# A four-layer graph kernel written out turn by turn, in place of a loop on the engines

## The chip, the cores and the metric

The kernel runs on one core of a Trainium2 chip. The metric is the device time of one execution in microseconds (us); lower is better. The times shown are medians of several executions.

## The reference

The input is 64 graphs of 128 nodes with 384 features, `x` (64, 128, 384), and their adjacency matrices `adj` (64, 128, 128). Four layers follow one another, and each is a residual block with a layer norm:

```
x = layernorm(x + L0(x, adj))   # 2 rounds: masked scores through two weights, exp, weighted sum, norm, relu
x = layernorm(x + L1(x, adj))   # attention of 12 heads with 2*adj as bias
x = layernorm(x + L2(x, adj))   # 2 rounds: h h^T, softmax * adj, split in upper, diagonal and lower part, norm, relu
x = layernorm(x + L3(x, adj))   # attention of 12 heads with adj as bias
```

All graphs are independent of each other. The result is `x` in float32, in the shape of the input.

## The kernel before

The 64 graphs are worked on as 32 pairs. Products with weights run as three products of 16-bit halves (`w_hi`, `w_lo`, and the halves of the activations), which is why most matmuls of L569 come in threes. All weights stay in SBUF.

The order of the work is written by hand. The table `WALK` lists 227 steps, such as `--L1:S2` or `--L1:X1.lo`. A step belongs to a layer (L0 to L3), and its dashes tell how many turns it lies back: in turn k a step with n dashes works on pair k - n. So one **turn** does a bit of up to five pairs, and the pairs pass through the layers as in a pipeline. 32 pairs and at most 4 turns back (`MOST_BACK`) make 36 turns (`TURNS`). Each engine goes through the same walk and issues those steps that are its own: SP the transfers, PE the matmuls, ACT and DVE the work that reads PSUM, POOL small work in SBUF. The engines are tied to each other by semaphores that count: `Counter.until` (L188) works out from the walk what a semaphore stands at when a step of a pair has been done, and the waiting engine waits for this count.

Turns 0 to 5 (`LOOP_START` is 6) and 32 to 35 are written out. The 26 turns 6 to 31 are a loop on each engine, `Fori(LOOP_START, PAIRS - LOOP_TURNS + 1, LOOP_TURNS)`, of 13 iterations with two turns each (`LOOP_TURNS` is 2). In the loop the engine keeps the turn in a register `reg`. The count that a step waits for is then no constant: `Counter.value` returns

```
return count if turn.reg is None else turn.reg * self.per_turn() + count
```

so that the engine works the count out in registers ahead of each wait. `linked` in the block of VectorE does the same for `vector_link`, by which DVE waits for its own earlier instructions, 32 times a turn (`VECTOR_LINKS`). `Turn.index` gives SP the place in DRAM, also from the register.

Lines that the text speaks of: the loops stand at L551 (SP), L775 (PE), L919 (ACT), L1240 (DVE) and L1336 (POOL). The loop's first step for DVE is `--L1:X1.lo` (L1186, `pt_lo<-ps,pt_hi`), and for PE `--L1:S2` (L738, `ps<-stack_k,stack_q`). PE waits there for DVE to have read the PSUM tile that S2 is to fill, which is X1.lo's or a later reader's (`tile_free`, L618); after it come the transposes of L3's input (L600). The last steps of a turn on PE are those of `L0:H0` (L569, `w_hi` and `w_lo` with `L_ht`). L712 is a transpose of L2's step X0 or X1.

Of the kernel before, what the change touches and what calls it, by code (L numbers as in the profile page):

```python
# [31 lines left out]
PAIRS = NG // 2  # L32
# [57 lines left out]
}  # L90
LAST_READ["L3"] = LAST_READ["L1"]

VECTOR_LINKS = 32


WALK = """
# [34 lines left out]
MOST_BACK = max(back for _, back, _ in ORDER)  # L131
WHERE = {(kind, step): (n, back) for n, (kind, back, step) in enumerate(ORDER)}

LOOP_TURNS = 2
LOOP_START = 1 + MOST_BACK + (PAIRS - 1 - MOST_BACK) % LOOP_TURNS
TURNS = PAIRS + MOST_BACK


class Turn:


    def __init__(self, k, reg=None):
        self.k, self.reg = k, reg

    def before(self, n=1):
        return Turn(self.k - n, self.reg)

    def from_on(self, k):

        return self.reg is not None or self.k >= k  # L150

    def index(self):

        return self.k if self.reg is None else self.reg + self.k


def last_before(kind, step, turn, job):
# [21 lines left out]
class Counter:  # L179
# [2 lines left out]
        self.places = [(kind, event, WHERE[(kind, step)][0], WHERE[(kind, step)][1], amount)  # L182
                       for kind, listed in events.items() for event, step, amount in listed]

    def per_turn(self):
        return sum(amount for *_, amount in self.places)

    def until(self, kind, event, turn):  # L188

        place, back = [(p, b) for k, e, p, b, _ in self.places if (k, e) == (kind, event)][0]  # L190
        total = 0
        for _, _, other, other_back, amount in self.places:
            pairs = turn.k + back - other_back + (other <= place)
            total += amount * (pairs if turn.reg is not None else min(max(pairs, 0), PAIRS))
        return total

    def value(self, count, turn):
        return count if turn.reg is None else turn.reg * self.per_turn() + count


class Signal(Counter):
# [3 lines left out]
        self.sem = sem  # L205

    def at(self, kind, event, turn):
        return self.value(self.until(kind, event, turn), turn)


class Tiles:
# [16 lines left out]
    def user_before(self, kind, job, turn):  # L228

        users = self.users[PLACE[(kind, job)]]  # L230
        n = [(k, j) for _, _, k, j in users].index((kind, job))
        for m in range(n - 1, n - 1 - (MOST_BACK + 2) * len(users), -1):
            _, back, other, other_job = users[m % len(users)]
            pair = turn.before(back - users[n][1] - m // len(users))
            if turn.reg is not None or 0 <= pair.k < PAIRS:
                return other, other_job, pair
        return None


def graph_stack_kernel(nc, x, adj, adj_t, weights_t, vectors, out):  # L240
    ctx = ExitStack()
    with ctx:
# [3 lines left out]
        def sem(name):  # L246
            return ctx.enter_context(nc.semaphore(name))
# [109 lines left out]
        ps = Tiles(sem("ps_full"), {"V": sem("ps_read_vector"), "S": sem("ps_read_scalar")}, psum)  # L357
# [56 lines left out]
        def filled(kind, job, turn, *readers):  # L414


            counts = [ps.full.until(kind, job, turn)]
            counts += [ps.full.until(k, j, t) for k, j, t in readers if t.from_on(0)]
            return ps.full.sem, ps.full.value(max(counts), turn)

        def steps_of(turn):

            walk = []
            for kind, back, step in ORDER:
                if turn.reg is not None or 0 <= turn.k - back < PAIRS:
                    job, _, part = step.partition(".")
                    walk.append((kind, job, part, Turn(turn.k - back, turn.reg)))
            return with_weights(walk, turn.k) if turn.reg is None and turn.k < 2 else walk

        def with_weights(walk, k):  # L430

            mixed = []

            def take_up_to(n):
                while weights_mixed["n"] < min(n, len(WEIGHTS)):
                    mixed.append(("W", str(weights_mixed["n"]), "", None))
                    weights_mixed["n"] += 1

            if k == 0:
                weights_mixed["n"] = 0  # L440
            for step in walk:
                kind, job, part, _ = step
                if kind == "L0" and job in FIRST_WEIGHT and not part:
                    take_up_to(FIRST_WEIGHT[job] + 1)
                elif kind == "L0" and (job, part) == ("I", "hi"):
                    take_up_to(1)
                elif kind != "L0" and part != "load" and job != "load":
                    take_up_to(len(WEIGHTS))
                mixed.append(step)
                if kind == "L0" and part and part not in ("add", "adj", "root"):  # L450
                    take_up_to(weights_mixed["n"] + 1)
            return mixed

        weights_mixed = {"n": 0}
        links = {"n": 0}
# [4 lines left out]
        def _(sp):  # L460
# [22 lines left out]
            def do(kind, job, part, turn):  # L483
                if kind == "W":
                    n = int(job)
# [7 lines left out]
                        load_params([n for n in rows if n not in L0_ROWS], [n for n in cols if n not in L0_COLS],  # L493
                                    params_loaded)
                    return
                pair = turn.index()
                if kind == "L0" and job in ("load", "edges") and not turn.from_on(1):
                    return
                if (kind, job) == ("L0", "load"):
# [25 lines left out]
                elif part in ("stack_hi", "stack_lo"):  # L525

                    n = "QK".index(job)
# [17 lines left out]
                    sp.wait_ge(a_norm["L3"].sem, a_norm["L3"].at("L3", "x", turn))  # L545
                    sp.dma_start(out_pairs[pair], x3[:, :, :]).then_inc(x3_stored.sem, 16)

            for n in range(LOOP_START):
                for step in steps_of(Turn(n)):
                    do(*step)  # L550
            with sp.Fori(LOOP_START, PAIRS - LOOP_TURNS + 1, LOOP_TURNS) as reg:  # L551
                for n in range(LOOP_TURNS):
                    for step in steps_of(Turn(n, reg)):
                        do(*step)
            for n in range(PAIRS, TURNS):
                for step in steps_of(Turn(n)):
                    do(*step)

# [4 lines left out]
        def _(pe):  # L563
# [45 lines left out]
            def tile_free(kind, job, turn, *sources):  # L609


                before = ps.user_before(kind, job, turn)
                jobs = [before] * (before is not None) + [(kind, source, turn) for source in sources]
                for e in "VS":
                    counts = [ps.read_by[e].until(k, j, t) for k, j, t in jobs
                              if LAST_READ[k][j][0] == e]
                    if counts:
                        pe.wait_ge(ps.read_by[e].sem, ps.read_by[e].value(max(counts), turn))  # L618

            def do(kind, job, part, turn):  # L620
                if kind == "W" or part or job not in JOBS[kind]:
# [147 lines left out]
                elif job == "Y":  # L769
                    row_projection(tile, f"{kind}_o", (t_hi, t_lo), full, turn)  # L770

            for n in range(LOOP_START):
                for step in steps_of(Turn(n)):
                    do(*step)
            with pe.Fori(LOOP_START, PAIRS - LOOP_TURNS + 1, LOOP_TURNS) as reg:  # L775
                for n in range(LOOP_TURNS):
                    for step in steps_of(Turn(n, reg)):
                        do(*step)
            for n in range(PAIRS, TURNS):
                for step in steps_of(Turn(n)):  # L780
                    do(*step)

# [2 lines left out]
        def _(act):  # L785
# [127 lines left out]
                        act.wait_ge(g_resid["L2"].sem, g_resid["L2"].at("L2", "x", turn.before()))  # L913
                    normalise(x_in[kind], a_small[kind], x_out[kind], a_norm[kind])

            for n in range(LOOP_START):
                for step in steps_of(Turn(n)):
                    do(*step)
            with act.Fori(LOOP_START, PAIRS - LOOP_TURNS + 1, LOOP_TURNS) as reg:  # L919
                for n in range(LOOP_TURNS):  # L920
                    for step in steps_of(Turn(n, reg)):
                        do(*step)
            for n in range(PAIRS, TURNS):
                for step in steps_of(Turn(n)):
                    do(*step)

# [2 lines left out]
        def _(dve):  # L929
            def linked(turn):  # L930

                links["n"] += 1
                if turn.reg is None:
                    return links["n"]
                return turn.reg * VECTOR_LINKS + (links["n"] - LOOP_START * VECTOR_LINKS)

            dve.memset(G["L0"]["h_l"][:, :, :], 1.0).then_inc(ones_ready, 1)
            dve.memset(v_hi[:, :, :, :], 1.0).then_inc(ones_ready, 1)
# [294 lines left out]
                    dve.tensor_scalar(a_small[kind][:, 22:24], variances(a_small[kind]), 1e-5, None, ALU.add)\  # L1233
                       .then_inc(a_var[kind].sem, 1)

            for n in range(LOOP_START):
                for step in steps_of(Turn(n)):
                    do(*step)
            before_loop = links["n"]
            with dve.Fori(LOOP_START, PAIRS - LOOP_TURNS + 1, LOOP_TURNS) as reg:  # L1240
                for n in range(LOOP_TURNS):
                    for step in steps_of(Turn(n, reg)):
                        do(*step)
            assert links["n"] - before_loop == LOOP_TURNS * VECTOR_LINKS, links["n"] - before_loop
            links["n"] = before_loop + (PAIRS - LOOP_START) * VECTOR_LINKS
            for n in range(PAIRS, TURNS):
                for step in steps_of(Turn(n)):
                    do(*step)

# [2 lines left out]
        def _(pool):  # L1252
# [77 lines left out]
                    pool.tensor_tensor(x_in[kind][:, :, :], x_in[kind][:, :, :], both_graphs(rows[f"{kind}_bo"]),  # L1330
                                       ALU.add).then_inc(a_xb[kind].sem, 1)

            for n in range(LOOP_START):
                for step in steps_of(Turn(n)):
                    do(*step)
            with pool.Fori(LOOP_START, PAIRS - LOOP_TURNS + 1, LOOP_TURNS) as reg:  # L1336
                for n in range(LOOP_TURNS):
                    for step in steps_of(Turn(n, reg)):
                        do(*step)
            for n in range(PAIRS, TURNS):  # L1340
                for step in steps_of(Turn(n)):
                    do(*step)

# [43 lines left out]
```

## Time and profile before

| what | value |
|---|---|
| median of 3 runs | 3234.02 us (3233.38 to 3238.06) |
| the profiled execution's own time | 3234.49 us |
| its span in the trace | 3232.8 us |
| PE busy (matmuls) | 2984.8 us, 92% of the span |
| weight loads, DVE, ACT, POOL busy | 70%, 77%, 51%, 21% |
| mean granted TensorE clock | 0.969 of full speed |
| instructions | 74418 |

Times in the trace count from the start of the span. A turn takes a little under 100 us. PE issues 856 matmuls in each full turn (27392 by 32 pairs), so a stretch that begins and ends at the same matmul of two neighbouring turns is exactly one turn long. Here the cut lies at a matmul of `L0:H0`, a few matmuls ahead of the turn's end on PE, and the turns named below are cut there. An instruction of a sequencer (a register operation, a branch, a wait) isn't counted as busy time of its engine.

### The profile page before, as it was taken

What the parts mean: (1) busy time and instruction counts of PE and PEld (TensorE: products, weight loads), DVE (VectorE), ACT (ScalarE), POOL (GpSimd) and SP (SyncE); (2) the same over time, 40 slices, a digit from 0 to 9 for tenths busy, and PEclk for the clock granted to TensorE, in tenths of its full rate; (3) what the DMA queues carried; (4) which work ended last, traced back from release to release, by engine and by line L of the source; (5) the groups of instructions that cost most, each with busy time, mean ns of one, the idle gap of its engine ahead of it and who ended that gap; (6) DMA issues with size and microseconds to landing.
All of it is one profiled execution on the core that took longest, in us unless ns stands there. A gap on an engine that the chain in (4) does not pass through costs nothing.

```text
span 3232.8 us, 74418 instructions
## 1 busy us (share of the span) xinstructions
PE 2984.8 (92%) x27392; PEld 2273.7 (70%) x27392; DVE 2485.5 (77%) x5398; ACT 1641.8 (51%) x3413; POOL 678.3 (21%) x654
## 2 busy tenths in 40 slices
PE   4699999999999999999999999999999999999974
PEld 3567777777777777777777777777777777777653
DVE  5478878878778877877877887887788788788753
ACT  4345555455455555545545555555555554555542
POOL 1112122212212221212221221222121222122110
PEclk7799999999999999999999999999999999999986
DMA  7111111111111111111111111111111111111100
GB/s 195 27 36 40 48 41 36 43 44 42 40 40 43 36 44 46 38 46 41 36 43 44 40 41 40 43 37 44 48 33 48 40 35 44 44 41 40 40 16 26
DMA packets 244187, 141.56 MB, mean 44 GB/s; under 512 B 29312, under 2 KB 243840, under 8 KB 243840
## 3 DMA queue, kind: packets, MB, share of 16 engines
q1 hardware_dynamic: 243840, 136.70, 16.3%
q8 instruction: 247, 4.05, 0.5%
q14 instruction: 100, 0.82, 0.1%
HBM read 48.50 MB, written 12.58 MB: 19 GB/s over the span
## 4 chain that ended last, share of the span: by engine, by line
PE 59%; DVE 17%; issue 16%; ACT 3%; DVEq 2%; POOL 1%; SPq 1%; DMA 0%; POOLq 0%; ACTq 0%
PE ps L569 42%; PE ps L697 4%; PE ps L600 4%; PE ps L746 3%; PE ps L686 2%; DVE pt_lo L1186 2%; PE ps L738 2%; DVEq L946 2%; DVE L_h_l L1051 1%; DVE L_h_l L1036 1%; DVE L_h_l L1016 1%; DVE L_neg_max L1165 1%; DVE L_small L943 1%; SPq L541 1%; POOL L_small L1312 1%
## 5 line engine op out<-in xcount | busy, mean ns | idle before, releaser
L889 ACT ACTIVATE sc<-sc,L_neg_max 128x128 f32<-128x128 f32 x1536 | 471.7, 390 | 388.5 <-DVE L_neg_max L1165 384.2
L569 PE MATMUL ps<-w_hi,L_ht_hi 128*128 128x384 f16 x1536 | 502.7, 327 | 0.3 <-ACT expu L879 0.3
L569 PE MATMUL ps<-w_lo,L_ht_hi 128*128 128x384 f16 x1536 | 502.3, 327 | 0.0
L569 PE MATMUL ps<-w_hi,L_ht_lo 128*128 128x384 f16 x1536 | 502.1, 327 | 0.0
L1312 POOL TENSOR_TENSOR L_small<-L_small,neg_half 128x2 f32<-128x2 f32 x192 | 144.9, 755 | 1676.0 <-DVE L_small L1233 866.2
L569 PE MATMUL ps<-L_ht_hi,w_hi 128*128 128x256 f16 x1152 | 318.5, 277 | 14.0 <-issue 6.8
L569 PE MATMUL ps<-a_ht_hi,w_hi 128*128 128x256 f16 x1152 | 315.9, 274 | 4.7 <-DVE a_ht_lo L981 4.7
L569 PE MATMUL ps<-L_ht_lo,w_hi 128*128 128x256 f16 x1152 | 318.3, 276 | 0.0
L569 PE MATMUL ps<-L_ht_hi,w_lo 128*128 128x256 f16 x1152 | 318.2, 276 | 0.0
L569 PE MATMUL ps<-a_ht_lo,w_hi 128*128 128x256 f16 x1152 | 315.8, 274 | 0.0
L569 PE MATMUL ps<-a_ht_hi,w_lo 128*128 128x256 f16 x1152 | 315.6, 274 | 0.0
L1186 DVE TENSOR_TENSOR pt_lo<-ps,pt_hi 128x768 f16<-128x768 f32 x256 | 238.2, 951 | 59.4 <-issue 32.5
L835 ACT ACTIVATE pt_hi<-ps 128x768 f16<-128x768 f32 x256 | 200.6, 810 | 125.1 <-PE ps L746 125.1
L1178 DVE SCALAR_TENSOR_TENSOR sc<-adj,ps 128x768 f32<-128x768 f32 x256 | 242.1, 946 | 25.4 <-PE ps L738 25.1
L1165 DVE TENSOR_REDUCE L_neg_max<-sc 128x6 f32<-128x768 f32 x256 | 242.0, 945 | 3.4
L1316 POOL TENSOR_TENSOR h_r<-h_r,row_L_br 128x768 f32<-128x768 f32 x64 | 134.2, 2097 | 453.7 <-ACT h_r L865 453.7
L569 PEld LDWEIGHTS ps<-w_hi,L_ht_lo 128*128 128x128 f16 x1536 | 150.7, 98 | 100.4 <-issue 1.5
L569 PEld LDWEIGHTS ps<-w_hi,L_ht_hi 128*128 128x128 f16 x1536 | 150.9, 98 | 88.6 <-issue 1.3
L569 PEld LDWEIGHTS ps<-w_lo,L_ht_hi 128*128 128x128 f16 x1536 | 150.8, 98 | 88.2 <-issue 1.0
L746 PE MATMUL ps<-ident,sc 128*128 128x128 f32 x1536 | 202.7, 275 | 9.5 <-ACT sc L889 7.8
L746 PEld LDWEIGHTS ps<-ident,sc 128*128 128x128 f32 x1536 | 177.0, 142 | 21.1 <-issue 8.6
L789 ACT ACTIVATE x<-x,L_small 128x384 f32<-128x384 f32 x128 | 83.2, 698 | 214.0 <-DVE L_small L1072 214.0
(146 smaller groups left out, 7711.8 us busy)
## 6 DMA issues: line engine op xcount, KB each, us to landing
stack_q<-qk_hi SPq DMA_DIRECT2D x512, 48.0 KB, 1.9
stack_k<-qk_hi SPq DMA_DIRECT2D x512, 48.0 KB, 1.9
adj<-adj SPq DMA_DIRECT2D x128, 128.0 KB, 2.5
x<-x SPq DMA_DIRECT2D x32, 384.0 KB, 3.1
stack_q<-qk_lo SPq DMA_DIRECT2D x256, 48.0 KB, 1.9
stack_k<-qk_lo SPq DMA_DIRECT2D x256, 48.0 KB, 1.9
out<-x SPq DMA_DIRECT2D x32, 384.0 KB, 2.8
adjt<-adj_t SPq DMA_DIRECT2D x32, 128.0 KB, 2.9
```

Source lines behind the costliest of these rows:

```text
L569: mm = pe.matmul(tile, a(k), b(k), start=(k == 0 and n == 0), stop=(k == C - 1 and n == 2))
L600: mm = pe.transpose(tile[:, c * T + g * P:c * T + (g + 1) * P], source[:, g, c * P:(c + 1) * P], ident[:, :])
L697: mm = pe.matmul(tile[:, g * 512:g * 512 + D], gated[:, side, g, :], h[:, g, 0:D], start=(side == 0), stop=(side == 1))
L746: mm = pe.transpose(tile[:, h * P:(h + 1) * P], sc[:, int(l) % 2, h, :], ident[:, :])
L789: a = act.activation(dst[:, g, :], z[:, g, :], ACT.Identity, bias=small[:, 30 + g:31 + g], scale=small[:, 28 + g:29 + g])
L835: act.activation(pt_hi[:, h0:h0 + HB, :], heads_of(ps.tile(kind, job)), ACT.Copy)\
L889: e = act.activation(sc[:, b % 2, h, :], sc[:, b % 2, h, :], ACT.Exp, bias=neg_max[kind][:, b, h:h + 1])
L1165: dve.tensor_reduce(neg_max[kind][:, b, :], sc[:, b % 2], AX_X, ALU.max, negate=True)\
L1178: dve.scalar_tensor_tensor(sc[:, b % 2], edges, 2.0 if kind == "L1" else 1.0, heads_of(ps.tile(kind, job)), ALU.mult, ALU.add)\
L1186: dve.tensor_tensor(pt_lo[:, h0:h0 + HB, :], heads_of(ps.tile(kind, job)), pt_hi[:, h0:h0 + HB, :], ALU.subtract)\
L1312: pool.tensor_tensor(small[:, at:at + 2], small[:, 22:24], power[:, :], ALU.pow).then_inc(rt.sem, 1)
L1316: pool.tensor_tensor(h_r[:, :, :], h_r[:, :, :], both_graphs(rows[f"L2_br{l}"]), ALU.add)\
```

## The change

No engine has a loop any more: all 36 turns are written out on each. The order of the steps is the same. All counts that are waited for are constants, and the places in DRAM too. `Turn` loses its register, `Counter.value`, `per_turn`, `Turn.index` and `VECTOR_LINKS` go.

```diff
-LOOP_TURNS = 2
-LOOP_START = 1 + MOST_BACK + (PAIRS - 1 - MOST_BACK) % LOOP_TURNS
 TURNS = PAIRS + MOST_BACK
...
-            total += amount * (pairs if turn.reg is not None else min(max(pairs, 0), PAIRS))
+            total += amount * min(max(pairs, 0), PAIRS)
         return total
-
-    def value(self, count, turn):
-        return count if turn.reg is None else turn.reg * self.per_turn() + count
...
     def at(self, kind, event, turn):
-        return self.value(self.until(kind, event, turn), turn)
+        return self.until(kind, event, turn)
...
                 links["n"] += 1
-                if turn.reg is None:
-                    return links["n"]
-                return turn.reg * VECTOR_LINKS + (links["n"] - LOOP_START * VECTOR_LINKS)
+                return links["n"]
...
-            for n in range(LOOP_START):
-                for step in steps_of(Turn(n)):
-                    do(*step)
-            with pe.Fori(LOOP_START, PAIRS - LOOP_TURNS + 1, LOOP_TURNS) as reg:
-                for n in range(LOOP_TURNS):
-                    for step in steps_of(Turn(n, reg)):
-                        do(*step)
-            for n in range(PAIRS, TURNS):
+            for n in range(TURNS):
                 for step in steps_of(Turn(n)):
                     do(*step)
```

The last piece stands in the same way in the blocks of the other four engines.

On DVE, at the end of the loop's second turn, the program before stands so (`ISA` is a wait that stands by itself, and a name in brackets is the semaphore that an instruction waits for):

```order
L949 REGISTER_ALU
L1085 TENSOR_SCALAR L_small<-L_small 128x2 [waits vector_link]
L992 REGISTER_ALU
L995 REGISTER_ALU [waits ps_full]
L998 REGISTER_ALU [waits g_masks]
L999 TENSOR_TENSOR L_gated<-ps,masks 128x512 [waits L0_exp_adj]
L1072 SCALAR_TENSOR_TENSOR L_small<-L_small 128x2 [waits L2_root]
L1240 REGISTER_ALU
L1240 COMPARE_AND_BRANCH
```

The same place of a turn, and the first steps of the next, in the changed program (its lines are 36 lower there):

```order
L1049 TENSOR_SCALAR L_small<-L_small 128x2 [waits vector_link]
L963 TENSOR_TENSOR L_gated<-ps,masks 128x512 [waits L0_exp_adj,g_masks,ps_full]
L1036 SCALAR_TENSOR_TENSOR L_small<-L_small 128x2 [waits L2_root]
L1150 TENSOR_TENSOR pt_lo<-ps,pt_hi 128x768 [waits L1_hi] x2
L1129 TENSOR_REDUCE L_neg_max<-sc 128x6 [waits ps_read_vector]
```

The register operations and the branch are gone, and no other instruction has moved. The loop's body on DVE has 218 rows of REGISTER_ALU for two turns, and that on PE 129.

On PE, at the loop's entry, the program before stands so:

```order
L569 MATMUL ps<-w_hi,L_ht_lo 128x384
L775 UNCONDITIONAL_BRANCH
L775 ISA
L738 MATMUL ps<-stack_k,stack_q 128x128 [waits ps_read_vector]
L738 MATMUL ps<-stack_k,stack_q 128x128 x5
L618 REGISTER_ALU
L661 ISA [waits ps_read_vector]
L600 MATMUL ps<-ident,x 128x128 [waits L2_norm]
```

The same place in the changed program:

```order
L549 MATMUL ps<-w_hi,L_ht_lo 128x384
L718 MATMUL ps<-stack_k,stack_q 128x128 [waits ps_read_vector]
L718 MATMUL ps<-stack_k,stack_q 128x128 x5
L580 MATMUL ps<-ident,x 128x128 [waits L2_norm,ps_read_vector]
```

What moved is again only the sequencer's own work. In the changed program the one branch left on an engine is the one that ends its block.

## Rows read from the trace of the kernel before

**Rows 1.** The page: its head, and PE in the part on busy time.
```profile
span 3232.8 us, 74418 instructions
...
PE 2984.8 (92%) x27392; PEld 2273.7 (70%) x27392; DVE 2485.5 (77%) x5398; ACT 1641.8 (51%) x3413; POOL 678.3 (21%) x654
```

**Rows 2.** Stretches: turns 4, 5, 6, 7, 8, 22, then turns 8 to 31 in one.
```profile
core 0: us, PE busy (x) PEld busy (x) DVE busy (x) ACT busy (x) POOL busy (x), PEclk, DMA share, GB/s
315.74:409.10 93.36, 91.23 (x858) 70.04 (x857) 76.31 (x169) 50.57 (x107) 20.97 (x21) 1.00 0.17 42
409.10:502.46 93.36, 91.22 (x857) 70.04 (x856) 76.13 (x168) 50.49 (x107) 20.97 (x21) 1.00 0.16 42
...
502.46:596.25 93.79, 91.25 (x858) 70.08 (x856) 76.57 (x169) 50.58 (x106) 20.82 (x21) 1.00 0.16 42
596.25:689.98 93.73, 91.24 (x858) 69.92 (x856) 76.41 (x168) 50.45 (x106) 21.14 (x20) 1.00 0.16 42
689.98:787.61 97.63, 92.90 (x859) 70.91 (x856) 76.68 (x169) 50.64 (x106) 20.97 (x21) 0.98 0.16 41
...
2028.71:2124.93 96.22, 91.59 (x858) 69.99 (x857) 76.59 (x169) 50.63 (x106) 20.95 (x21) 1.00 0.16 41
...
689.98:2983.96 2293.98, 2207.46 (x20547) 1688.94 (x20545) 1837.07 (x4033) 1212.90 (x2544) 505.18 (x480) 0.99 0.16 41
```

**Rows 3.** One line's instructions: the loops' branches, ns min/median/max, of PE, DVE and ACT.
```profile
L775 PEldq COMPARE_BRANCH  x13: 83/3445/3786, 689.0 to 2982.9; - x13
...
L1240 DVEq COMPARE_BRANCH  x13: 59/72/72, 689.7 to 2983.6; - x13
...
L919 ACTq COMPARE_BRANCH  x13: 40/45/45, 687.3 to 2981.2; - x13
```

**Rows 4.** Timeline around the first jump back, PE and DVE; [idle before <-releaser].
```profile
691.61 0.33 PE L569 MATMUL ps<-w_hi,L_ht_lo 128*128 128x384 f16 x1
...
692.68 1.82 DVE L1186 TENSOR_TENSOR pt_lo<-ps,pt_hi 128x768 f16<-128x768 f32 x2 [2.71 <-issue]
...
693.70 0.51 PE L738 MATMUL ps<-stack_k,stack_q 96*128 96x128 f16 x6 [1.77 <-DVE pt_lo L1186]
...
694.64 0.72 PE L600 MATMUL ps<-ident,x 128*128 128x128 f32 x3 [0.43 <-DVE pt_lo L1186]
```

**Rows 5.** Waits of DVE over the whole span: us, times, longest us.
```profile
DVE pt_lo L1186 <- issue: 32.5, 13, 2.9
```

**Rows 6.** Timeline at the same place between two written-out turns (4 and 5).
```profile
409.70 0.94 DVE L1186 TENSOR_TENSOR pt_lo<-ps,pt_hi 128x768 f16<-128x768 f32 x1
...
410.88 0.50 PE L738 MATMUL ps<-stack_k,stack_q 96*128 96x128 f16 x6
```

**Rows 7.** A stretch right behind the first jump back; columns as in rows 2.
```profile
694.87:698.28 3.41, 3.41 (x45) 2.73 (x43) 2.76 (x4) 2.25 (x7) 0.00 (x0) 0.50 0.00 0
```

**Rows 8.** One line's instructions: DVE's register operations of line L1184.
```profile
L1184 DVEq ALU_OP  x143: 40/40/52, 502.7 to 2901.2; - x143
```

**Rows 9.** Timeline: the same transposes of PE in turn 5, then in turn 7.
```profile
456.41 0.44 PE L712 MATMUL ps<-ident,L_exp_adj 128*128 128x128 f32 x2 [0.96 <-DVE pt_lo L1186]
...
643.75 0.44 PE L712 MATMUL ps<-ident,L_exp_adj 128*128 128x128 f32 x2 [1.18 <-DVE pt_lo L1186]
```

**Rows 10.** DMA queues that carry instructions, in turn 5: packets, MB, share.
```profile
q8 instruction: 7, 0.11, 0.5%
q14 instruction: 2, 0.02, 0.1%
```

**Rows 11.** The same queues in the 24 turns 8 to 31.
```profile
q8 instruction: 192, 3.15, 0.6%
q14 instruction: 72, 0.59, 0.1%
```

**Rows 12.** The stretch behind the loop, turns 32 to 35; columns as in rows 2.
```profile
2983.96:3232.80 248.84, 176.26 (x1488) 128.39 (x1486) 149.96 (x315) 96.90 (x211) 37.71 (x32) 0.82 0.11 27
```

More of the change, by code:

```diff
@@ L91 @@
 LAST_READ["L3"] = LAST_READ["L1"]
-VECTOR_LINKS = 32
 WALK = """
@@ L132, with __init__ @@
 WHERE = {(kind, step): (n, back) for n, (kind, back, step) in enumerate(ORDER)}
-LOOP_TURNS = 2
-LOOP_START = 1 + MOST_BACK + (PAIRS - 1 - MOST_BACK) % LOOP_TURNS
 TURNS = PAIRS + MOST_BACK
 class Turn:
-    def __init__(self, k, reg=None):
-        self.k, self.reg = k, reg
+    def __init__(self, k):
+        self.k = k
     def before(self, n=1):
-        return Turn(self.k - n, self.reg)
+        return Turn(self.k - n)
     def from_on(self, k):
-        return self.reg is not None or self.k >= k
-    def index(self):
-        return self.k if self.reg is None else self.reg + self.k
+        return self.k >= k
 def last_before(kind, step, turn, job):
@@ L183, in __init__ @@
                        for kind, listed in events.items() for event, step, amount in listed]
-    def per_turn(self):
-        return sum(amount for *_, amount in self.places)
     def until(self, kind, event, turn):
@@ L234, in user_before @@
             pair = turn.before(back - users[n][1] - m // len(users))
-            if turn.reg is not None or 0 <= pair.k < PAIRS:
+            if 0 <= pair.k < PAIRS:
                 return other, other_job, pair
@@ L418, in filled @@
             counts += [ps.full.until(k, j, t) for k, j, t in readers if t.from_on(0)]
-            return ps.full.sem, ps.full.value(max(counts), turn)
+            return ps.full.sem, max(counts)
         def steps_of(turn):
@@ L424, in steps_of @@
             for kind, back, step in ORDER:
-                if turn.reg is not None or 0 <= turn.k - back < PAIRS:
+                if 0 <= turn.k - back < PAIRS:
                     job, _, part = step.partition(".")
-                    walk.append((kind, job, part, Turn(turn.k - back, turn.reg)))
-            return with_weights(walk, turn.k) if turn.reg is None and turn.k < 2 else walk
+                    walk.append((kind, job, part, Turn(turn.k - back)))
+            return with_weights(walk, turn.k) if turn.k < 2 else walk
         def with_weights(walk, k):
@@ L495, in do @@
                     return
-                pair = turn.index()
+                pair = turn.k
                 if kind == "L0" and job in ("load", "edges") and not turn.from_on(1):
@@ L546, in do @@
                     sp.dma_start(out_pairs[pair], x3[:, :, :]).then_inc(x3_stored.sem, 16)
-            for n in range(LOOP_START):
-                for step in steps_of(Turn(n)):
-                    do(*step)
-            with sp.Fori(LOOP_START, PAIRS - LOOP_TURNS + 1, LOOP_TURNS) as reg:
-                for n in range(LOOP_TURNS):
-                    for step in steps_of(Turn(n, reg)):
-                        do(*step)
-            for n in range(PAIRS, TURNS):
+            for n in range(TURNS):
                 for step in steps_of(Turn(n)):
@@ L617, in tile_free @@
                     if counts:
-                        pe.wait_ge(ps.read_by[e].sem, ps.read_by[e].value(max(counts), turn))
+                        pe.wait_ge(ps.read_by[e].sem, max(counts))
             def do(kind, job, part, turn):
@@ L770, in do @@
                     row_projection(tile, f"{kind}_o", (t_hi, t_lo), full, turn)
-            for n in range(LOOP_START):
-                for step in steps_of(Turn(n)):
-                    do(*step)
-            with pe.Fori(LOOP_START, PAIRS - LOOP_TURNS + 1, LOOP_TURNS) as reg:
[L776 to L779, printed above, removed]
+            for n in range(TURNS):
                 for step in steps_of(Turn(n)):
@@ L914, in do @@
                     normalise(x_in[kind], a_small[kind], x_out[kind], a_norm[kind])
[L916 to L923, printed above, removed]
+            for n in range(TURNS):
                 for step in steps_of(Turn(n)):
@@ L1234, in do @@
                        .then_inc(a_var[kind].sem, 1)
[L1236 to L1246, printed above, removed]
+            for n in range(TURNS):
                 for step in steps_of(Turn(n)):
@@ L1331, in do @@
                                        ALU.add).then_inc(a_xb[kind].sem, 1)
[L1333 to L1340, printed above, removed]
+            for n in range(TURNS):
                 for step in steps_of(Turn(n)):
```

## The prediction

> **What bounds the kernel now.** I read the page first. PE is busy for 92% of the span [rows 1], and no other engine comes near, so what counts is what keeps PE from its next matmul. Since the program repeats one turn 26 times in the loop, I then cut the span into turns, at the same matmul of each. The reader is to see three kinds of turn there [rows 2]. A written-out turn between full neighbours (turns 4 and 5) takes 93.36 us. A turn inside an iteration of the loop takes 93.73 (turn 7). A turn that begins with the jump back takes 97.63 (turn 8). The matmuls are the same in all three, 856 by count, and PE is busy for 91.2 us in the first two. So the loop costs time in two ways, a little in each turn, and much more at each jump. The kernel holds its own control: the changed program is made of the first kind alone.
>
> Then I looked at what stands at the jump. On PE the branch takes 3445 ns in the median, and 83 the one time that it isn't taken [rows 3]; with 13 iterations it is taken 12 times. DVE's branch itself reads 72 ns, but its next instruction, X1.lo, starts 2.71 us after the one before it had ended, and waits for nothing that the profile shows [rows 4]. Over the span DVE has 13 such waits at this line, 32.5 us together and 2.9 the longest [rows 5]: one for each jump, and one more that must be short. At the same place of a written-out turn the line stands without any wait, and so does the S2 of PE behind it [rows 6]. The chain at the jump is this: PE's last matmul of the turn ends at about 691.9; its sequencer has been in the branch since 689.0 and is through at about 692.5; S2 then waits for DVE, which is late by its own jump, until 693.70; PE stands idle for 1.77 us there, and for 0.43 more in front of the transposes [rows 4]. So DVE's late restart sets the end, and PE's own lies some 1 us under it. Of ACT's branch nothing is seen beyond its 45 ns [rows 3].
>
> There is a third part. Right behind the jump TensorE's granted clock stands at 0.50, which is 1.2 instead of 2.4 GHz, for 3.41 us [rows 7]. What PE did before was to stand idle. Turn 22 also begins with a jump and has no such stretch, its clock reads 1.00; it takes 96.22 us, and turn 8, at 0.98, takes 97.63 [rows 2].
>
> **The sum, part by part.**
>
> 1. *The jumps.* The 24 turns 8 to 31 take 2293.98 us [rows 2], and half of them begin with a jump. At turn 7's 93.73 each they would take 24 x 93.73 = 2249.5, so the 12 jumps cost 2293.98 - 2249.5 = 44.5 us, 3.71 each. Of this the late restart is 96.22 - 93.73 = 2.49 each, which is 29.9 us for 12, and the half clock is the rest, 14.6 us. All of it is on PE's path, since it is read from the length of the turns, and not from the idle time of an engine. The change removes the jumps, so this goes to nothing. What takes its place is the code of the next turn, which the engine reaches without a jump, as between turns 4 and 5.
>
> 2. *The registers.* DVE's loop has 218 register operations for two turns, at 40 ns each [rows 8] some 4.4 us a turn, and PE's has 128 besides that of the branch. Nearly all of it lies beside work: the turn is longer by 0.37 us only. Where it comes through is seen, for one, at the transposes of L2's step X0, which PE starts when DVE has let go of the tile: it waits 0.96 us for DVE in turn 5 and 1.18 in turn 7 [rows 9]. In turns 8 to 31 this is 24 x (93.73 - 93.36) = 8.9 us, in turn 6 0.43 and in turn 7 0.37 [rows 2], so 9.7 us together. What lies hidden is worth nothing and I cost it at nothing; PE's matmuls are its cover.
>
> 3. *The code.* The changed program is longer, and all of its instructions are fetched once. The loop's are fetched again in each iteration anyway: in the 24 turns the two queues of instructions moved 192 and 72 packets [rows 11], that is 8 and 3 a turn, and in turn 5 they moved 7 and 2 [rows 10]. So the traffic falls, if anything. What no row shows is a fetch at every place of a turn, since the borders of the fetched blocks will lie elsewhere in each of the 26 turns. Bounds: nothing, as in turns 4 and 5, and a whole jump, 3.71 us, for each that is not hidden. I take nothing, since turn 5 fetched 9 packets, no fewer than the loop's turns by much, and takes the same 93.36 us as turn 4. A gain is excluded, for those turns show no wait that could shrink.
>
> 4. *The ends.* The first 502 us and the last 248.84 [rows 12] hold the same instructions before and after. The last part runs with a mean clock of 0.82 and PE far from full, so its length depends a little on where the half-speed stretches fall. Such a stretch behind a jump costs 14.6/11 = 1.3 us, if 11 of 12 jumps have one; three more or three fewer are 4 us, my estimate for this part.
>
> Together 44.5 + 9.7 = 54.2 us less. The profiled execution took 3234.49 us (1.7 more than its span), so the sum gives 3180.3; the median of the runs stands 0.5 lower at 3234.02, so against the median I expect **3180 us**, 1.7% less. About 0.2%, 6.5 us, is what a measurement of this kernel can tell from no change.
>
> **The rivals.**
>
> *The wait behind the jump is not the jump's.* DVE's and PE's branches would then cost their own time only. By DVE's 72 ns that is 12 x 0.07 = 0.9 us, and with the registers 10.6 us less in all: 3223. For it speaks that the profile names no cause, only "issue". Against it: PE's branch itself is recorded at 3445 ns when taken and 83 when not, and X1.lo has no wait between written-out turns [rows 3, 6]. The Trainium skill's page Advanced Engine Details and Errata gives, under Control Flow Timing, about 108 ns for a compare-and-branch; by this the jumps would cost 12 x 0.108 = 1.3 us and the time would come to 3223 as well. The 83 ns of the untaken branch is near that figure; the taken one on PE is not [rows 3]. Chance 0.03.
>
> *The registers are not what makes 0.37 us a turn.* Something else about the second pass through code could, and would then stay: 3234.0 - 44.5 = 3190. Against it: turn 6, the loop's first pass, has 0.43 already, right beside turn 5 without it [rows 2]. Chance 0.05.
>
> *The half clock stays.* PE is then a little fuller than now, and the stretches at 0.50 might come on their own: 3234.0 - 54.2 + 14.6 = 3194. Against it: in turns 4 to 7 PE is as full as it will be, and the clock reads 1.00 in each [rows 2]. Chance 0.03.
>
> *Slower: code arrives late in straight code.* DVE or PE runs into the border of a fetched block before the next has come, at places that turns 4 and 5 don't have. Each time costs a jump's 3.71 us at most, since that is what a restart from nothing costs. One in each of the 26 turns would be 96.5 us, and 3180 + 96.5 = 3277; from 15 times on (15 x 3.71 = 56) the change brings no gain. For it speaks only that the written-out code is new at every step. Against it: the fetches of turns 4 and 5 are all hidden, and DVE's waits for "issue" at L1186 number 13, which the jumps and the loop's entry make up [rows 5]. Chance 0.03 for the two sides of 15 together.
>
> That the change does not do what it says can be put aside: the changed program's own rows have neither branch nor register operation at the two places shown.
>
> **How the numbers follow.** The forecast has 0.86, the rivals 0.03, 0.05, 0.03 and 0.03. The forecast's own range is 3180 less 4 for the ends and less 2 to 3 for the spread of the medians, so 3173, and up as far as the registers' whole 9.7 us, 3190, which is the second rival. 3173 to 3190 holds the forecast and that rival, about 0.9, less what I may have missed. Faster by over 0.2% are the forecast and the first three rivals, 0.97, of which I take 0.01 off; slower by over 0.2% is most of the last, 0.03; 0.01 lies between.
>
> **What would show it.** Right: all turns from 4 to 31 at 93.3 to 93.4 us with a clock of 1.00; DVE's X1.lo without a wait for "issue"; no branch on PE but the last; the register operations gone. The first rival would leave some 2.5 us of idle PE at every second turn's start, the second 93.7 us a turn, the third stretches at 0.50 in the middle of the run, and the last DVE or PE waits for "issue" of 2 to 3 us, scattered over the turn and at other places in each. The prediction is wrong if the turns in the middle don't come out alike, or if the first 502 or the last 249 us differ by more than 4 us.

## The result and the profile after

| | before | written out |
|---|---|---|
| median | 3236.03 us (4 runs) | 3186.88 us (4 runs, 3186.09 to 3187.4) |
| ratio | | 0.9848, 95% interval 0.9831 to 0.9865 |
| span of the profiled execution | 3232.8 us | 3184.3 us |
| instructions | 74418 | 68143 |
| mean granted TensorE clock | 0.969 | 0.973 |

The kernel became 49 us faster. The forecast was 54 us and 3180, in a range of 3173 to 3190.

The page of the kernel after, its head and PE's busy time, then the two queues of instructions:

```profile
span 3184.3 us, 68143 instructions
...
PE 2968.3 (93%) x27392; PEld 2264.6 (71%) x27392; DVE 2483.9 (78%) x5398; ACT 1642.2 (52%) x3413; POOL 674.3 (21%) x654
...
q8 instruction: 217, 3.56, 0.5%
q14 instruction: 97, 0.79, 0.1%
```

PE's busy time, 2984.8 us before [rows 1], fell by 16.5 us although its matmuls are the same 27392: a matmul at half the clock counts longer (turn 8 before has 92.90 us of it at a clock of 0.98, turn 22 has 91.59 at 1.00, rows 2). The gain of 48.5 us in the span is 32 us of idle time and 16.5 of slow matmuls. The instructions' queues move less than before, where they moved 247 and 100 packets.

The turns of the kernel after, cut at the same matmul as those of before: turns 5, 8, 20, 21, 22, and turns 4 to 31 in one; below them the stretch behind turn 31. The columns are those of rows 2, the granted clock is the third from the right.

```profile
405.79:499.15 93.36, 91.22 (x858) 69.99 (x856) 76.33 (x169) 50.58 (x107) 20.96 (x21) 1.00 0.17 42
685.88:779.56 93.68, 91.24 (x858) 70.02 (x856) 76.51 (x169) 50.45 (x107) 20.95 (x21) 1.00 0.16 42
1806.66:1901.98 95.32, 91.42 (x859) 69.92 (x856) 77.95 (x169) 50.56 (x107) 20.41 (x21) 1.00 0.16 41
1901.98:1995.35 93.37, 91.24 (x858) 70.01 (x857) 76.35 (x169) 50.56 (x107) 20.97 (x21) 1.00 0.16 42
1995.35:2090.66 95.31, 91.44 (x857) 69.90 (x856) 77.91 (x169) 50.55 (x107) 20.42 (x21) 1.00 0.16 41
312.44:2930.95 2618.51, 2554.91 (x23971) 1959.74 (x23968) 2141.03 (x4705) 1415.56 (x2969) 585.48 (x561) 1.00 0.16 42
...
2930.95:3184.30 253.35, 180.89 (x1488) 130.60 (x1486) 149.86 (x315) 96.71 (x211) 37.50 (x32) 0.81 0.10 26
```

The reader is to see four things. Turn 5 stands for most of the 28 full turns: they take 93.36 us, with a jump's 97.63 and the loop's 93.73 of rows 2 nowhere left. The clock reads 1.00 over all 28. Turn 8 is 0.32 us longer (turn 16, not shown, by 0.08) and turns 20 and 22 are 1.95 us longer, which the forecast did not have. And the stretch behind turn 31 is 4.5 us longer than before [rows 12], while turn 4 begins 3.3 us earlier than before (312.44 against 315.74, rows 2).

So the 48.5 us come about like this: 28 turns went from 2983.96 - 315.74 = 2668.22 us to 2618.51, which is 49.7 less; the part ahead gave 3.3; the part behind took 4.5.

PE's busy time tells what the part behind turn 31 is made of: with 1488 matmuls each time it is 180.89 us now and was 176.26 [rows 12]. That is 4.63 us more, so the whole lengthening lies in slower matmuls and none in idle time.

Where the 1.95 us come from is seen on DVE and POOL. Timeline of turn 20, then the same place of turn 19 (start, length, and in brackets the idle time ahead and what ended it):

```profile
1846.30 0.16 DVE L1009 TENSOR_TENSOR L_small<-L_small 128x2 f32<-128x2 f32 x1 [0.46 <-DVE L_h_l L1000]
...
1847.80 1.81 POOL L1270 TENSOR_TENSOR h_r<-h_r,row_L_br 128x768 f32<-128x768 f32 x1 [2.76 <-ACT h_r L838]
1847.88 2.55 DVE L1042 SCALAR_TENSOR_TENSOR L_h_l<-L_h_l,x 128x768 f32<-128x768 f32 x1
...
1851.35 0.34 PE L549 MATMUL ps<-w_hi,L_ht_hi 128*128 128x384 f16 x1 [1.60 <-DVE pt_lo L1150]
...
1752.57 0.16 DVE L1009 TENSOR_TENSOR L_small<-L_small 128x2 f32<-128x2 f32 x1
...
1754.15 0.96 DVE L1042 SCALAR_TENSOR_TENSOR L_h_l<-L_h_l,x 128x768 f32<-128x768 f32 x1
...
1754.43 2.36 POOL L1270 TENSOR_TENSOR h_r<-h_r,row_L_br 128x768 f32<-128x768 f32 x1 [2.77 <-ACT h_r L838]
```

In turn 19 DVE's residual of L0 (`F.res`, L1042) starts 0.28 us ahead of POOL's bias of `h_r` (`hr0.bias`, L1270), takes 0.96 us, and POOL's takes 2.36. In turn 20 DVE is 0.35 us late at the short L1009 (POOL starts 1.50 us behind it there and 1.86 in turn 19), POOL starts 0.08 us first, and now POOL takes 1.81 and DVE 2.55. Each time the second of the two seems to wait until the first has done: POOL ends 1.68 us after DVE in turn 19, DVE 0.82 us after POOL in turn 20, each a little less than it takes when it starts first. PE then waits 1.60 us for DVE. The short instructions that start late lie on a grid: counted among all of DVE's instructions in the trace, those at 742.51 us (turn 8), 1846.30 (turn 20) and 2032.84 (turn 22) are the 1343rd, the 3647th and the 4031st, from 0, each 63 more than a multiple of 128. That this is a border of the fetched code is worked out so: a packet of q14 is 0.79 MB / 97 = 8 KB, the two queues moved 3.56 + 0.79 = 4.35 MB for 68143 instructions, which is 64 bytes each, and so such a packet holds 128 instructions; experiment 6 bears it out. Row 5's 32.5 us at the first X1.lo of the loop are gone. These are DVE's only waits for "issue" that are left over the whole span:

```profile
DVE L_small L912 <- issue: 0.6, 3, 0.2
...
DVE L_small L911 <- issue: 0.4, 1, 0.4
```

### The profile page after: what moved, and what is told of

It reads as the page before. It is cut to its first block, busy times and chain, and to the rows that moved or that the text cites. A ratio compares the mean times of both kernels' runs of the same rounds, so it can differ in the third digit from the quotient of the medians.

```text
span 3184.3 us, 68143 instructions
## 1 busy us (share of the span) xinstructions
PE 2968.3 (93%) x27392; PEld 2264.6 (71%) x27392; DVE 2483.9 (78%) x5398; ACT 1642.2 (52%) x3413; POOL 674.3 (21%) x654
## 3 DMA queue, kind: packets, MB, share of 16 engines
q8 instruction: 217, 3.56, 0.5%
## 4 chain that ended last, share of the span: by engine, by line
PE 75%; DVE 15%; ACT 5%; issue 3%; DVEq 1%; SPq 1%; POOL 0%; DMA 0%; POOLq 0%; ACTq 0%
PE ps L549 55%; PE ps L677 5%; PE ps L726 4%; PE ps L580 4%; PE ps L718 2%; DVE pt_lo L1150 2%; PE ps L666 1%; ACT h_s L827 1%; DVE L_h_l L1015 1%; DVE L_h_l L980 1%; DVE L_h_l L1000 1%; DVE L_h_l L1042 1%; DVEq L910 1%; DVE L_ht_lo L945 1%; DVE L_ht_lo L952 1%
## 5 line engine op out<-in xcount | busy, mean ns | idle before, releaser
L1270 POOL TENSOR_TENSOR h_r<-h_r,row_L_br 128x768 f32<-128x768 f32 x64 | 131.3, 2051 | 455.3 <-ACT h_r L838 455.3
```

What stands on the lines that cost most here:

```text
L1270: pool.tensor_tensor(h_r[:, :, :], h_r[:, :, :], both_graphs(rows[f"L2_br{l}"]), ALU.add)\
```

## The experiments

Times are medians. The kernel before, measured beside each group of these kernels, took 3237.4 to 3238.2 us.

**1. The loop on PE alone.** The program of before, with the loop left on one engine; on the other four the piece reads

```diff
-            for n in range(LOOP_START):
...
-            for n in range(PAIRS, TURNS):
+            for n in range(TURNS):
```

> Only TensorE keeps the loop of 13 iterations (and the registers in its waits); the other four engines are written out. Theory (the late restart of VectorE sets the end of a jump, TensorE's own lies about 1 us under it): TensorE idles some 0.7 to 1.0 us at each of 12 jumps, 8 to 12 us in all, its register operations stay hidden: 3195 to 3200 us against 3187 of the written-out kernel. Rival (TensorE's own branch of 3.4 us is what costs): about 3.7 us a jump, 3187 + 44 = 3231.

3197.1 us, ratio 0.988 (0.9864 to 0.9897). Turns 7, 24 and 20 of this kernel, and below its branch and PE's waits for "issue" at S2:

```profile
592.12:685.46 93.34, 91.20 (x857) 70.05 (x856) 76.35 (x169) 50.52 (x107) 20.99 (x21) 1.00 0.16 42
2190.85:2284.89 94.04, 91.30 (x857) 69.96 (x856) 76.35 (x169) 50.51 (x107) 20.93 (x21) 1.00 0.17 42
1811.75:1907.90 96.15, 91.48 (x858) 69.92 (x857) 77.98 (x169) 50.52 (x107) 20.41 (x21) 1.00 0.16 41
```

```profile
L768 PEldq COMPARE_BRANCH  x13: 83/3407/3882, 684.4 to 2939.7; - x13
...
PE ps L731 <- issue: 8.6, 12, 1.1
```

The branch takes as long as before, but a jump costs 0.70 us only, at a clock of 1.00 (turn 24 against turn 7; the other turns with a jump, 20 and 22 aside, have 0.7 to 1.4): most of the 3.4 us pass while PE's array still works off what was issued, and PE idles for 8.6 us in 12 jumps. PE's registers cost nothing, 93.34 us. Turn 20 is longer by another 2 us, as in the kernel after, since DVE's code is the same.

**2. The loop on DVE alone.** The same edit, with DVE's loop kept.

> Only VectorE keeps the loop and the registers; the other four engines are written out. Theory: 12 restarts at 2.5 us (30 us), the half clock behind them (14 us) and up to 9.7 us of register operations: 3227 to 3241, with turns of 93.4 to 93.7 us without a jump and 97.1 to 97.7 with one. Rival (TensorE's branch is what costs): the registers alone, 3187 to 3197.

3235.76 us, ratio 0.9995 (0.9985 to 1.0005): one engine's loop brings back the whole time. Turns 7 and 24, and DVE's waits for "issue" at X1.lo:

```profile
596.47:690.36 93.89, 91.27 (x858) 69.91 (x857) 76.44 (x168) 50.46 (x106) 21.21 (x20) 1.00 0.16 42
2219.21:2316.68 97.47, 92.93 (x859) 70.73 (x856) 76.73 (x170) 50.56 (x106) 20.97 (x21) 0.98 0.16 41
...
DVE pt_lo L1165 <- issue: 32.6, 13, 2.9
```

The jump costs 97.47 - 93.89 = 3.58 us and pulls the clock down with it, as ten of the twelve do here; the registers cost 0.53 us a turn, rather more than the 0.37 with all engines in the loop.

**3. One jump in place of twelve.** All engines loop, with `LOOP_TURNS = 13`:

```diff
-LOOP_TURNS = 2
+LOOP_TURNS = 13
```

> Every engine keeps a loop with registers, but of 2 iterations with 13 turns each, so that one jump is left of 12. Theory (registers cost 0.37 us in each turn): 26 x 0.37 + one jump of 3.7 = 13.4 us over the written-out kernel, about 3200, all turns but one at 93.7. Rival (the 0.37 us come from running the same code again and not from registers): the first 13 turns at 93.36, the time at most 3187 + 13 x 0.37 + 3.7 = 3195.

3200.64 us, ratio 0.989 (0.9874 to 0.9907). Turn 8, in the first pass, and turn 19, behind the one jump:

```profile
689.23:782.89 93.66, 91.20 (x857) 70.02 (x856) 76.51 (x169) 50.53 (x106) 21.14 (x20) 1.00 0.16 42
1720.45:1818.30 97.85, 92.65 (x858) 70.91 (x856) 76.61 (x169) 50.62 (x106) 20.96 (x21) 0.98 0.16 41
```

All 13 turns of the first pass have the registers' 0.3 us or more already (93.66 to 94.00), so they are their price and not that of running code again, and a body 6.5 times as long makes a jump no dearer by much (4.2 us).

**4. A body of one turn.** `LOOP_TURNS = 1`, so 27 iterations and 26 jumps.

> Every engine keeps a loop with registers, with one turn in the body and 27 iterations, so 26 jumps over a distance half as long. Theory (a jump costs because the code of its target has to be fetched again, and only where the body is longer than what the engine holds; ScalarE's body of two turns, some 300 instructions, shows nothing at its jumps): VectorE's body of one turn is about as short as that, so its restart goes, and with it most of the jump: 27 x 0.37 = 10 us over the written-out kernel plus 0 to 1 us a jump for TensorE, 3197 to 3223. Rival (any taken jump costs the 3.7 us): 26 x 3.7 + 10 = 106 us more, 3293.

3224.46 us, ratio 0.9963 (0.9949 to 0.9977). Turns 8 and 16, each with a jump, PE's branch, and the one wait for "issue" that DVE has at X1.lo:

```profile
693.91:789.12 95.21, 91.64 (x858) 69.85 (x856) 76.75 (x168) 50.62 (x106) 20.97 (x21) 1.00 0.16 42
1453.90:1548.73 94.83, 91.45 (x859) 69.91 (x856) 76.70 (x168) 50.63 (x106) 20.98 (x21) 1.00 0.16 42
```

```profile
L775 PEldq COMPARE_BRANCH  x27: 83/3530/3860, 502.8 to 2970.9; - x27
```

```profile
DVE pt_lo L1186 <- issue: 0.2, 1, 0.2
```

Over twice as many jumps cost less: DVE's restart is gone, and a jump costs 94.83 - 93.73 = 1.1 us in turn 16 (0.8 to 1.6 over the 26), about what PE's alone cost in experiment 1. DVE's body has 307 instructions in the trace here and 600 before; ACT's of two turns, which shows no stall, has 308; PE's of one turn has 1796, and its branch takes 3.5 us still. Experiment 3 has the counterpart for the engines that never stalled. Its bodies of 13 turns hold 1958 instructions on ACT and 483 on POOL, and the loop's first register operation behind the branch (FUSED_REGOPS; its last start is the one behind the jump) comes some 2.5 us behind it there. In the kernel before it came 0.2 us behind ACT's first branch, which stands at 687.3 (last line):

```profile
L919 ACTq COMPARE_BRANCH  x2: 40/45/50, 1717.7 to 2940.6; - x2
L919 ACTq FUSED_REGOPS  x2: 50/53/56, 498.9 to 1720.2; - x2
...
L1336 POOLq COMPARE_BRANCH  x2: 44/44/45, 1719.4 to 2942.2; - x2
L1336 POOLq FUSED_REGOPS  x2: 50/54/59, 500.6 to 1722.0; - x2
...
L919 ACTq FUSED_REGOPS  x1: 50/50/50, 687.5 to 687.5; - x1
```

So a taken branch is cheap where the body is short and dear where it is long, on every engine whose body was tried at both lengths. All bodies of up to 308 instructions restart at once and all from 483 on stall, so whether the engines differ in the length that they can hold is not shown. The page Runtime: NRT & Kernel Launch of the Trainium skill says in its section Instruction fetch mechanics that a jump outside the fetched window waits for its target's code, and that PE holds 2048 instructions and most engines 512; the jumps here agree for DVE and ACT, and PE's 1796 and POOL's 483 with a stall lie under those figures, so there the measurement decides. The time came out 1.5 us above the upper end expected.

**5. The kernel after once more.** Unchanged.

> The written-out kernel itself, unchanged, on the chip of the next three. Theory (the late start of VectorE at two places follows from where the borders of the fetched code fall, which is fixed by the program): 3187 us, turns 20 and 22 again at 95.3 us, all other turns from 4 to 31 at 93.36 but turn 8 at 93.7. Rival (the two long turns are chance): other turns long, or none.

3188.08 us (3182.47 to 3188.92), ratio 0.9838. Turns 20 and 22 take 95.34 us each, turn 8 takes 93.70 and the rest 93.37 to 93.43. So the long turns are no chance.

**6. Borders of the code 8 instructions earlier.**

```diff
+            for c in range(8):
+                dve.memset(G["L0"]["small"][:, 55 + c:56 + c], 0.0)
             dve.wait_ge(consts_ready, 3)
```

> The written-out kernel with 8 tiny memsets on VectorE ahead of turn 0, so that each border of 128 of its instructions falls 8 instructions earlier in the turns. Theory (a border in front of the short steps just before the residual of L0 delays VectorE by 0.35 us, GpSimd's bias of h_r starts first, and VectorE's residual then takes 2.55 instead of 0.96 us): a border stands 64 or 72 instructions into the turn in turns 18 and 20 now, so these two take 95.3 us, turn 22 goes back to 93.36, and the small lag of turn 8 moves to turn 6; 3187 us. Rival (the place in time or a transfer of that turn is the cause): turns 20 and 22 stay long.

3186.21 us. Turns 18, 20 and 22:

```profile
1619.90:1715.22 95.32, 91.41 (x859) 70.00 (x857) 77.94 (x169) 50.56 (x107) 20.41 (x21) 1.00 0.16 41
1808.57:1903.88 95.31, 91.43 (x858) 69.92 (x856) 77.92 (x169) 50.56 (x107) 20.41 (x21) 1.00 0.16 41
1997.25:2090.60 93.35, 91.22 (x858) 70.06 (x856) 76.32 (x169) 50.55 (x107) 20.92 (x21) 1.00 0.17 42
```

The long turns moved to 18 and 20, as worked out from the grid of 128, and turn 6 took over turn 8's small lag (93.69). The borders are what makes DVE late.

**7. POOL kept from starting first.**

```diff
                     pool.wait_ge(ps.reader(kind, job), ps.read_by["S"].at(kind, job, turn))
+                    if job == "hr0" and turn.k + 1 < PAIRS:
+                        pool.wait_ge(g_resid["L0"].sem, g_resid["L0"].at("L0", "x", turn.before(-1)))
                     pool.tensor_tensor(h_r[:, :, :], h_r[:, :, :], both_graphs(rows[f"L2_br{l}"]), ALU.add)\
```

> The written-out kernel in which GpSimd's bias of h_r in round 0 of L2 also waits for VectorE's residual of L0 of the same turn, so that it never starts first. Theory (the order of these two instructions makes the long turns): turns 20 and 22 fall to 93.4 to 93.7 us, no residual takes over 1 us, 3187 - 3.5 = 3183 us. Rival (the fetch of code itself holds VectorE for 2 us there): the turns stay at 95.3. Second rival (the later bias delays the product behind it): all turns longer.

3181.57 us (3180.94 to 3182.2), ratio 0.9825 (0.9812 to 0.9839): faster than both kernels, 6.5 us under the median of the kernel after in experiment 5. Turns 20 and 22, and DVE's residual (ns, min/median/max):

```profile
1807.75:1901.46 93.71, 91.40 (x857) 69.99 (x856) 76.33 (x169) 50.55 (x107) 20.40 (x21) 1.00 0.17 42
1994.83:2088.53 93.70, 91.39 (x858) 69.94 (x857) 76.32 (x169) 50.56 (x107) 20.38 (x21) 1.00 0.16 42
```

```profile
L1042 DVE SCALAR_TENSOR_TENSOR L_h_l<-L_h_l,x x64: 948/960/962, 82.6 to 3111.2; 128x768 f32<-128x768 f32 x64
```

The border's 0.34 us stays, the rest of the 1.95 goes. Between the two profiles the full turns give 3.9 us; most of the rest lies in the part behind turn 31 (250.75 us against 253.53), where half-speed stretches fall otherwise. Since the runs of experiment 5 spread down to 3182.47, only the 3.9 us of the full turns are put down to the wait.

**8. A filler ahead of the residual, too small.**

```diff
+                    if kind == "L0":
+                        for c in range(8):
+                            dve.memset(g_small[:, 55 + c:56 + c], 0.0)
                     dve.scalar_tensor_tensor(g_z[:, :, :], g_z[:, :, :], 0.0, x_in[kind][:, :, :],
```

> The written-out kernel with 8 tiny memsets on VectorE straight ahead of the residual of L0 in each turn, some 0.5 us, so that GpSimd's bias of h_r starts first everywhere. Theory (whichever of the two starts second waits for the whole of the other): VectorE's residual takes 2.4 to 2.6 us in nearly all turns, each turn is 1.9 to 2.2 us longer, 3187 + 28 x 2 = 3240. Rival (the 2.55 us come from the fetch of code): the residual stays at 0.96, each turn 0.3 to 0.6 us longer, at most 3204.

3189.41 us, neither of the two. Eight memsets of one column took 0.1 us together, not 0.5: DVE still led by 0.17 to 0.18 us, and only turns 8 and 18 were long (95.3). The filler was mis-sized, and the run tells the two theories apart no further.

**9. A filler of half a microsecond.**

```diff
+                    if kind == "L0":
+                        dve.bn_stats(g_small[:, 54:60], rows["L0_a"][:, :])
                     dve.scalar_tensor_tensor(g_z[:, :, :], g_z[:, :, :], 0.0, x_in[kind][:, :, :],
```

> As the run before with the memsets, which took only about 0.1 us together and turned the order of the two in two turns alone: now the filler ahead of the residual of L0 is one statistics instruction over 384 columns of a constant row, 0.47 us by its step in the trace, more than the 0.28 us by which VectorE leads. Theory (whichever of the two starts second waits for the whole of the other): GpSimd's bias starts first in nearly all turns, VectorE's residual takes some 2.3 to 2.5 us there, each such turn is 95.2 to 95.4 us, 3187 + 26 x 1.95 = 3238. Rival (the 2.55 us come from the fetch of code): the residual stays at 0.96, each turn is at most 0.47 us longer, at most 3200.

3245.22 us, ratio 1.0022 (1.0012 to 1.0032): one instruction more a turn eats the whole gain. Turns 20 and 21, and one place in the timeline:

```profile
1845.73:1941.05 95.32, 91.41 (x859) 70.00 (x857) 78.29 (x170) 50.58 (x107) 20.44 (x21) 1.00 0.16 41
1941.05:2036.37 95.32, 91.41 (x858) 69.99 (x857) 78.32 (x170) 50.56 (x107) 20.42 (x21) 1.00 0.16 41
```

```profile
1886.87 1.81 POOL L1272 TENSOR_TENSOR h_r<-h_r,row_L_br 128x768 f32<-128x768 f32 x1 [2.76 <-ACT h_r L838]
1887.07 2.43 DVE L1044 SCALAR_TENSOR_TENSOR L_h_l<-L_h_l,x 128x768 f32<-128x768 f32 x1
```

Every turn from 4 to 31 is 95.3 to 95.8 us now. The filler reads 0.56 us in the trace and puts the residual off by 0.48. POOL starts first in 30 turns, by 0.19 to 0.55 us, in most of them with no border within 20 instructions ahead, and the residual takes 2.43 us in most of them and 2.09 where POOL's lead is the longest. It always ends 0.82 us after POOL does.

**10. The same wait of POOL in the looped kernel.** The edit of experiment 7 in the program of before.

> The looped kernel of before with the same extra wait of GpSimd's bias on VectorE's residual that the written-out kernel was given. Theory (in the loop VectorE always leads GpSimd there, by 0.15 to 0.29 us): nothing changes, 3234 to 3238 us. Rival (the wait is a gain by itself, whatever the loop): 4 to 6 us less.

3235.04 us, ratio 0.9994 (0.9984 to 1.0004). In the loop there was nothing for the wait to mend. Turn 8 of this kernel settles something else:

```profile
688.97:785.25 96.28, 91.58 (x857) 69.98 (x856) 76.61 (x169) 50.63 (x106) 20.38 (x21) 1.00 0.16 41
```

It begins with the same jump as turn 8 of before, but the clock stays at 1.00, and it takes 1.35 us less than the 97.63 there.

## Why the prediction was right, and where it was not

**What bounds the kernel.** That DVE's late restart sets the end of a jump and PE's lies under it was read from one place in the timeline, and experiments 1 and 2 show it: DVE's loop alone costs 3.58 us a jump, PE's alone 0.70 to 1.4. The clock's dip belongs to DVE's jump as well: it is there in experiment 2 (0.98) and not in experiment 1 (1.00), where PE idles less. That half the speed for 3.41 us is worth 1.3 us was read off turn 22 alone; the 1.35 us of turn 8 in experiment 10 agree.

**The jumps, 44.5 us.** Held. No turn of the kernel after has one, and the clock reads 1.00 throughout.

**The registers, 9.7 us.** Held: 93.36 in place of 93.73, and experiment 3 has the 0.3 us in a first pass. The second rival falls. DVE's registers by themselves are enough for it (0.53 in experiment 2), and PE's by themselves cost nothing (93.34 in experiment 1). Those of ACT, POOL and SP were not tried by themselves, and why the price is lower with all engines in the loop is open.

**The code: "I take nothing".** This is the step that failed. Measured are 28 turns at 2618.51 us, where 28 x 93.36 = 2614.1 was forecast: 4.4 us, of which 1.96 and 1.95 are turns 20 and 22 and 0.32 is turn 8. Turns that don't come out alike were the prediction's own sign of being wrong, and so it was at this step, if for 4.4 us only. The rival that code arrives late in straight code had the right event in it and the wrong price. A border delays DVE by at most 0.35 us, not by a jump's 2.6, and shows at seven of the 43 borders in turns 4 to 31 only. What decides it is open: in turn 22 the late L911 stands behind an instruction of 0.54 us, while other short instructions at a border start on time. What made it 1.95 was a step that no part of the prediction had, the order of DVE and POOL: a lead of 0.28 us in the written-out turns, turned round by 0.35. Turns 4 and 5 could not show it, since no border falls on those short instructions there. Experiments 6, 7 and 9 show each half by itself.

**The ends, 4 us.** By themselves -3.3 and +4.5, together +1.2; that they nearly cancel is luck. The second is a little over the 4 that the prediction named as its limit, another of its signs of being wrong. The mechanism it named fits: the mean clock behind turn 31 is 0.81 in place of 0.82 [rows 12], and PE's busy time there rose by 4.63 us with the same matmuls, which is all of the 4.5. Why the half-speed stretches fall otherwise was not tried.

So 54.2 less 4.4 and 1.2 leaves 48.6 us, and the span fell by 48.5.

**The other rivals.** The first fell with experiments 2 and 4: DVE's loop alone brings back the waits of 32.6 us at X1.lo, and a shorter body of the same loop takes them away. The third fell with the clock of 1.00 from turn 4 to turn 31.

## What to carry to other kernels

Cut the span of a looped kernel at the same instruction of each turn, and compare turns with a jump, turns without, and turns written out ahead of the loop: the price of loop and registers stands there before anything is changed. A jump's price is that of the engine whose restart ends last, and it depends on the length of that engine's body; a short body is the other way out for an engine (307 instructions on DVE restarted without a wait here), though PE's was still too long for it in experiment 4. And where two engines' instructions exclude each other and the lead is a few tenths of a microsecond, fix the order by a wait, for any small lag can turn it round.

## What the runs showed of the hardware that was not expected

Every 128 instructions of DVE's straight code there is a border. At 36 of the 43 in turns 4 to 31 no delay of over 0.05 us is seen. At the other seven the instruction there starts 0.08 to 0.35 us late; six of these instructions take under 0.2 us, and the seventh, of 0.96, is 0.08 late.

A loop's jump back was without a stall for bodies of up to 308 instructions (ACT in the kernel before, the next register operation 0.2 us behind the branch) and cost a restart of some 2.5 us or more for bodies of 483 and longer, on ACT and POOL too (experiments 3 and 4).

DVE's residual (both inputs in SBUF, 128x768 in float32) takes 0.96 us when it starts first and 2.43 to 2.58 when POOL's sum has started 0.05 to 0.2 us ahead of it; POOL's takes 1.81 when first and 2.33 to 2.55 when second. Over all runs the second ends 0.81 to 0.82 us after the first where it is DVE's, and 1.66 to 1.68 where it is POOL's, whatever the lead. The page SBUF — State Buffer of the Trainium skill says in its section Who interferes with whom that a DVE instruction with two SBUF inputs contends with a GpSimd instruction that reads SBUF, and that the pair of ports which the two share is an exclusive lock, so that the order of issue decides which of them is blocked. The rows of turns 19 and 20 and of experiment 9 agree.
